# Convolution stage: products added in pairs on VectorE, the kernel row split before it is expanded, squares on ScalarE

**Trace summary.** How to read it: one execution, slowest core, us unless ns; L and a number is a source line. 1 busy time by engine, 2 the same in 40 slices (tenths; PEclk the granted TensorE clock), 3 DMA queues, 4 the chain that set the end, 5 groups by cost and what they waited for, 6 DMA issues and landing times.

```text
span 1438.3 us, 27281 instructions
## 1 busy us (share of the span) xinstructions
PE 1195.1 (83%) x8776; PEld 1054.9 (73%) x8777; DVE 722.8 (50%) x1957; ACT 458.7 (32%) x775; POOL 840.8 (58%) x623
## 2 busy tenths in 40 slices
PE   6764999999999999399999998499999999993000
PEld 5653999999999999278888887388887888882000
DVE  4673777676776776763333333922332333323663
ACT  3675233433342432211112221133333333331122
POOL 5787889887887882445322263943777573004781
PEclk9897999999999999599999999799999999997555
DMA  7786232232332300135433363435455543335884
GB/s 262 234 250 190 67 100 93 74 101 75 92 100 67 100 23 31 66 125 208 164 117 117 119 231 105 172 130 193 152 192 195 190 153 109 106 105 169 289 310 144
DMA packets 88768, 205.75 MB, mean 143 GB/s; under 512 B 10272, under 2 KB 10272, under 8 KB 88688
## 3 DMA queue, kind: packets, MB, share of 16 engines
q1 hardware_dynamic: 65904, 133.38, 28.1%
q0 software_dynamic: 18432, 62.93, 12.5%
q10 hardware_dynamic: 4352, 8.39, 1.8%
HBM read 129.08 MB, written 75.58 MB: 142 GB/s over the span
## 4 chain that ended last, share of the span: by engine, by line
PE 75%; DMA 7%; DVE 6%; POOL 4%; issue 3%; ACT 2%; SPq 1%; ACTq 1%; DVEq 0%; POOLq 0%
PE ps L674 23%; PE ps L559 18%; PE ps L626 11%; PE ps L573 8%; PE ps L641 6%; DMA out<-o_y 4%; DMA a_x<-in_x_segments 3%; PE ps L664 2%; POOL o_g L1325 2%; PE ps L517 2%; PE ps L546 2%; PE ps L656 1%; PE ps L612 1%; DVE r_t L1101 1%; ACT a_x L715 1%
## 5 line engine op out<-in xcount | busy, mean ns | idle before, releaser
L674 PE MATMUL ps<-e_ws,e_xTh 128*128 x640 | 212.2, 414 | 22.1 <-DVE e_h L1118 9.2
L559 PE MATMUL ps<-c_kvh,c_gh 128*128 128x256 f32 (+1 forms) x640 | 202.9, 317 | 8.5 <-issue 6.2
L559 PE MATMUL ps<-c_kvh,c_gl 128*128 128x256 f32 (+1 forms) x640 | 192.4, 301 | 0.0
L559 PE MATMUL ps<-c_kvl,c_gh 128*128 128x256 f32 (+1 forms) x640 | 192.4, 301 | 0.0
L1222 POOL TENSOR_TENSOR c_kvl<-c_kv,c_kvh 128x1152 fp32r<-128x1152 f32 x32 | 120.8, 3775 | 75.9 <-ACT c_kvh L733 70.5
L1259 POOL DMA_INDIRECT sorted_rows<-m_x,r_slot x64 | 66.1, 1033 | 154.9 <-DMA m_x<-x_rows 113.2
L1289 POOL TENSOR_TENSOR e_ws<-e_w,one 128x3072 fp32r<-128x3072 f32 x16 | 84.9, 5307 | 121.1 <-PE ps L674 91.4
L674 PEld LDWEIGHTS ps<-e_ws,e_xTh 128*128 128x128 f32 x640 | 117.1, 193 | 45.1 <-issue 23.7
L1201 POOL TENSOR_TENSOR c_kv<-c_kT 128x1024 f32<-128x1024 f32 x64 | 143.4, 2261 | 0.0
L1325 POOL DMA_INDIRECT o_g<-sorted_results,r_slot x64 | 65.9, 1029 | 127.7 <-SPq L329 109.1
L559 PEld LDWEIGHTS ps<-c_kvh,c_gh 128*128 128x128 f32 x640 | 124.3, 194 | 9.3 <-issue 6.7
(11 more groups left out here) (182 smaller groups left out, 2643.8 us busy)
## 6 DMA issues: line engine op xcount, KB each, us to landing
e_x<-sorted_rows SPq DMA_DIRECT2D x80, 256.0 KB, 2.6
sorted_results<-e_y SPq DMA_DIRECT2D x80, 256.0 KB, 2.0
a_x<-in_x_segments SPq DMA_DIRECT2D x32, 512.0 KB
c_kT<-in_ctx SPq DMA_DIRECT2D x32, 384.0 KB, 3.2
x_reversed<-a_x SPq DMA_DIRECT2D x64, 128.0 KB, 2.7
c_g<-kernel_reversed SPq DMA_DIRECT2D x32, 256.0 KB, 3.9
c_xr<-x_reversed SPq DMA_DIRECT2D x32, 256.0 KB
x_rows<-c_n SPq DMA_DIRECT2D x32, 256.0 KB, 2.0
```

What stands on the lines that cost most here:

```text
L559: last = nc.tensor.matmul(acc, a[:, u % 2, g], b[:, u % 2, m, lo:hi], start=(n == 0), stop=(n == 3 * (NC - c) - 1))
L674: last = nc.tensor.matmul(bank, a[:, c * P:(c + 1) * P], b, start=(n == 0), stop=(n == 3 * rows - 1))
```

**Timings so far.**

| | before |
|---|---|
| median of 3 runs, us | 1438.79 (1437.87 to 1440.0) |
| profiled execution, us | 1439.93 |
| span in its trace, us | 1438.3 |
| TensorE matmuls busy | 1195.1 us (83%) |
| VectorE busy | 722.8 us (50%) |
| ScalarE busy | 458.7 us (32%) |
| GpSimd busy | 840.8 us (58%) |
| TensorE's share of the chain that ended last | 75% |
| of it convolution L559, fold L573 | 18%, 8% |

**Task.**

```python
kv = jnp.einsum('bhil,bhjl->bijhl', k_, v_)
kv_f = jnp.fft.rfft(kv, n=fft_size)
kernel_f = jnp.fft.rfft(ssm_kernel, n=fft_size)
y = jnp.fft.irfft(kv_f * kernel_f, n=fft_size)[..., :L]
out = y + kv * D[None, None, None, :, None]
out = jnp.einsum('bijhl,bhil->bjhl', out, q_)
...
x = _layernorm(x + _L0_xattn_ref(ctx_2048, ctx_2048, x, L0_xattn_ssm_kernel, L0_xattn_D, 8), axis=-1)
```

**Modification.** VectorE adds the first two tiles of c_za of a chunk to the third and fourth (`halve`, one operation for two chunks), and the fold transposes six tiles for each chunk in place of eight. In c_zb the products of the second and third diagonal are made by three operations in place of four. VectorE's order within a head becomes: terms of chunk 0, low part of the next head's products, terms of chunk 1, first addition, residual and statistics of the previous head, terms of chunks 2 and 3, second addition. The kernel row is split into high and low once for all heads, before it goes to DRAM, and both parts are loaded expanded for each head; the split of c_g on ScalarE and GpSimd is gone. The squares in c_kv are made by ScalarE, where GpSimd made them.

```diff
@@ -87,10 +87,8 @@
 
     x_rows = x.rearrange("b n d -> (b n) d")
     x1r = nc.dram_tensor("x1_reversed", (B * N, D), F32).ap()
-    krev = nc.dram_tensor("kernel_reversed", (H, KW), F32)
-    krev_rows = krev.ap()
-
-    hankel = bass.AP(krev, 0, [[KW, H], [1, P], [1, L]])
+    krev = [nc.dram_tensor(f"kernel_reversed_{part}", (H, KW), F32) for part in ("high", "low")]
+    hankel = [bass.AP(t, 0, [[KW, H], [1, P], [1, L]]) for t in krev]
 
     x2r = nc.dram_tensor("x2_rows", (NT * P, D), F32).ap()
     x2s = nc.dram_tensor("x2_with_shared", (NT * P, D), F32).ap()
...
@@ -134,6 +130,9 @@
         XR = 4
         e_x = keep("e_x", [P, XR, D])
         o_b = keep("o_b", [P, 8, D])
+        o_rows = o_b[0:H].rearrange("h u d -> h (u d)")
+        p_kern, p_rev = o_rows[:, 0:L], o_rows[:, L:L + KW]
+        p_hi, p_lo = (o_rows[:, at:at + KW].bitcast(F32R) for at in (L + KW, L + 2 * KW))
 
         r_l, r_q, r_o1, r_o2 = (keep(f"r_v{i}", [P, NT * E]) for i in range(4))
         zeros = keep("zeros", [P, D])
...
@@ -168,7 +167,7 @@
 
         CR = 8
         c_xr = sbc("c_xr", [P, CR, D])
-        c_gl = sbc("c_gl", [P, 2, L], F32R)
...
@@ -177,9 +176,8 @@
 
         c_kv = sbc("c_kv", [P, 2, NC, KV])
         c_kvh = sbc("c_kvh", [P, 2, NC, KV], F32R)
-        c_kvl = sbc("c_kvl", [P, 2, NC, KV], F32R)
-        c_g = sbc("c_g", [P, 4, L])
-        c_gh = sbc("c_gh", [P, 2, L], F32R)
+        c_gh = sbc("c_gh", [P, 4, L], F32R)
+        c_gl = sbc("c_gl", [P, 4, L], F32R)
         c_kT = sbc("c_kT", [P, 4, NC, EXT * B])
         c_scope.close()
...
@@ -372,27 +372,30 @@
 
             def load_context(h, u, r):
                 wait(sp, c_kvd, h - 3)
+                wait(sp, c_sq, h - 3)
                 sp.dma_start(c_kT[:, u % 4].rearrange("p c w -> p (c w)"),
                              ctxT[bass.ds(h, 1)].rearrange("o p w -> (o p) w")).then_inc(ck_in[u % 4], 16)
-                wait(sp, c_gld, h - 3)
-                sp.dma_start(c_g[:, u % 4, :], hankel[bass.ds(h, 1)].rearrange("o m s -> (o m) s")
-                             ).then_inc(cg_in[u % 4], 16)
+                wait(sp, c_y, (h - 3) * 4)
+                for dst, rows in ((c_gh, hankel[0]), (c_gl, hankel[1])):
+                    sp.dma_start(dst[:, u % 4, :].bitcast(F32), rows[bass.ds(h, 1)].rearrange("o m s -> (o m) s")
+                                 ).then_inc(cg_in[u % 4], 16)
 
             def store_kernel(s, u, r):
                 if isinstance(s, int) and s == 0:
-                    sp.wait_ge(s_rev0, 1)
-                    sp.wait_ge(s_revd, 1)
-                    sp.dma_start(krev_rows, p_rev[:]).then_inc(s_krev, 16)
+                    sp.wait_ge(s_khi, 1)
+                    sp.dma_start(krev[0].ap(), p_hi.bitcast(F32)).then_inc(s_krev, 16)
+                    sp.wait_ge(s_klo, 1)
+                    sp.dma_start(krev[1].ap(), p_lo.bitcast(F32)).then_inc(s_krev, 16)
 
             def load_ahead(s, u, r):
 
                 h = s - (NSEG - AR) if isinstance(s, int) else -1
                 if 0 <= h < 4:
                     if h == 0:
-                        sp.wait_ge(s_krev, 16)
+                        sp.wait_ge(s_krev, 32)
                     load_context(h, h, 0)
 
-            pipelined(sp, NSEG, AR, [(load, 0), (load_constants, 5), (store_kernel, 7), (store, 7), (load_ahead, 8)])
+            pipelined(sp, NSEG, AR, [(load, 0), (load_constants, 5), (store, 7), (store_kernel, 7), (load_ahead, 8)])
             for u in range(4):
                 sp.wait_ge(x_out[u], 32 * NSEG // 4)
             after_attention(sp)
@@ -556,18 +559,18 @@
                     for m in range(NC - c):
                         g = slice((c + m) * P, (c + m + 1) * P)
                         for a, b in ((c_gh, c_kvh), (c_gh, c_kvl), (c_gl, c_kvh)):
-                            last = nc.tensor.matmul(acc, a[:, u % 2, g], b[:, u % 2, m, lo:hi],
+                            last = nc.tensor.matmul(acc, a[:, u % 4, g], b[:, u % 2, m, lo:hi],
                                                     start=(n == 0), stop=(n == 3 * (NC - c) - 1))
                             n += 1
                 last.then_inc(c_y, 1)
 
             def fold(h, u, c):
 
-                pe.wait_ge(c_z, h * 4 + (c + 1))
+                pe.wait_ge(c_s, h * 2 + (c // 2 + 1))
                 if c == 0:
                     wait(pe, c_ad, h - 1)
                 acc = ps[:, 6 + u % 2, c * P:(c + 1) * P]
-                terms = [c_za[:, c, d] for d in range(ND)]
+                terms = [c_za[:, c, d] for d in (0, 1, ND - 1)]
                 terms += [c_zb[:, c, d] for d in range(ND - 2)]
                 for n, z in enumerate(terms):
                     last = nc.tensor.matmul(acc, z, ident[:], start=(n == 0), stop=(n == len(terms) - 1),
@@ -577,7 +580,7 @@
             def conv_first(h, u, r):
                 pe.wait_ge(c_kvld, h + 1)
                 pe.wait_ge(c_kvlu, h + 1)
-                pe.wait_ge(c_gld, h + 1)
+                pe.wait_ge(cg_in[u % 4], (r * 2 + u // 4 + 1) * 32)
                 conv(h, u, 0)
 
             def chunk(c):
@@ -722,19 +725,28 @@
                 nc.scalar.activation(dst[:, u % 2, :, 0:W], src, ACT.Copy).then_inc(done, 1)
                 nc.scalar.activation(dst[:, u % 2, :, W:EXT * B], src[:, :, 0:EXT * B - W], ACT.Copy).then_inc(done, 1)
 
-            def g_high(h, u, r):
-                act.wait_ge(cg_in[u % 4], (r * 2 + u // 4 + 1) * 16)
-                wait(act, c_y, (h - 1) * 4)
-                nc.scalar.activation(c_gh[:, u % 2], c_g[:, u % 4], ACT.Copy).then_inc(c_ghd, 1)
+            def kernel_high(s, u, r):
+                if isinstance(s, int) and s == 0:
+                    act.wait_ge(s_rev0, 1)
+                    act.wait_ge(s_revd, 1)
+                    nc.scalar.activation(p_hi[:], p_rev[:], ACT.Copy).then_inc(s_khi, 1)
+
+            def squares(h, u, r):
+                act.wait_ge(ck_in[u % 4], (r * 2 + u // 4 + 1) * 16)
+                wait(act, c_kvhd, h - 1)
+                wait(act, c_kvld, h - 1)
+                wait(act, c_kvlu, h - 1)
+                nc.scalar.activation(c_kv[:, u % 2, :, 0:W], c_kT[:, u % 4, :, 0:W], ACT.Square).then_inc(c_sq, 1)
 
             def kv_high(h, u, r):
                 act.wait_ge(c_kvd, h + 1)
+                act.wait_ge(c_sq, h + 1)
                 wait(act, c_y, (h - 1) * 4)
                 nc.scalar.activation(c_kvh[:, u % 2], c_kv[:, u % 2], ACT.Copy).then_inc(c_kvhd, 1)
 
-            pipelined(act, NSEG, AR, [(normalise, 6), (exp, 1)])
+            pipelined(act, NSEG, AR, [(normalise, 6), (exp, 1), (kernel_high, 7)])
+            squares(0, 0, 0)
             kv_high(0, 0, 0)
-            g_high(0, 0, 0)
             after_attention(act)
 
             def but_first(step):
@@ -768,7 +780,7 @@
                 nc.scalar.activation(r_l[:, bass.ds(h * E, E)], ps[:, 1, 0:E], ACT.Copy).then_inc(r_lc, 1)
 
             pipelined(act, H, CR, [(copy_logits, 7), (but_first(kv_high), 1),
-                                    (but_first(g_high), 1), (copy_x2T, 6), (copy_q, 1), (c_normalise, 5)])
+                                    (copy_x2T, 6), (copy_q, 1), (c_normalise, 5), (but_first(squares), 0)])
 
             after_conv(act)
 
@@ -887,7 +899,12 @@
                 dve.wait_ge(s_rev, 1)
                 nc.vector.tensor_tensor(p_rev[:, L - 1:L], p_rev[:, L - 1:L], p_d[:], ALU.add).then_inc(s_revd, 1)
 
-            pipelined(dve, NSEG, AR, [(reverse_kernel, 6), (statistics, 4), (row_max, 0), (divide, 2)])
+            def kernel_low(s, u, r):
+                if isinstance(s, int) and s == 0:
+                    dve.wait_ge(s_khi, 1)
+                    nc.vector.tensor_tensor(p_lo[:], p_rev[:], p_hi[:].bitcast(F32), ALU.subtract).then_inc(s_klo, 1)
+
+            pipelined(dve, NSEG, AR, [(reverse_kernel, 6), (statistics, 4), (row_max, 0), (divide, 2), (kernel_low, 7)])
             after_attention(dve)
 
             def low(dst, bank, high):
@@ -910,21 +927,25 @@
                     ps[:, bank, KV_FAR:KV_MID].unsqueeze(1).to_broadcast([P, 2, W // 2]),
                     q[:, DH // 2 * B:EXT * B].rearrange("p (two w) -> p two w", two=2), ALU.mult)
 
-                for d in range(1, ND - 1):
-                    for a0, a1 in ((0, DH - d), (DH - d, DH)):
-                        to = (a0 + d) % DH * B
-                        last = nc.vector.tensor_tensor(zb[:, d - 1, to:to + (a1 - a0) * B],
-                                                       y[:, d // 2, d % 2, a0 * B:a1 * B], q[:, a0 * B:a1 * B], ALU.mult)
+                for a0, a1 in ((0, DH - 1), (DH - 1, DH)):
+                    to = (a0 + 1) % DH * B
+                    nc.vector.tensor_tensor(zb[:, 0, to:to + (a1 - a0) * B],
+                                            y[:, 0, 1, a0 * B:a1 * B], q[:, a0 * B:a1 * B], ALU.mult)
+
+                z2, y2 = zb[:, 1], y[:, 1]
+                for a0, n, to, apart in ((0, DH - 3, 2, W + B), (DH - 2, 2, 0, W + B), (DH - 3, 1, DH - 1, B)):
```

(47 more changed lines are left out.)

**Forecast.** The prediction took TensorE to bound the convolution stage, at about 13.25 us a head. From 1438.8 us it took 28 for fewer transposes, added 3 for waits and took 1 at the first head: 1413 us, range 1407 to 1425.

**After the run.** Run time went up by 2.1%.

The changed kernel took 1469.57 us (median of 4 runs, 1465.82 to 1470.35) against 1438.61 us for the kernel before in the same session: a ratio of 1.0206, 95% interval 1.0186 to 1.0227. It is slower by 31 us, where 1413 us was forecast.

The account below looks back on a forecast made before the run.

Parts of the forecast that it names:

- TensorE sets the pace, and six transposes in place of eight save 0.87 us a head: Convolution stage: TensorE busy 417.8 of 424 us; two fewer transposes for each of four chunks take 0.87 us from a head.
- The 28 us for the stage: Convolution stage: the time saved over 32 heads by the fewer transposes on TensorE, at 0.87 us a head.
- It fits, but the order is tight: VectorE in the convolution stage: work a head rises from 9.4 to about 10.5 us, against 12.4 for TensorE.
- 3 us in all for the waits: Convolution stage: loss allowed because terms of chunk 2 finish just when TensorE wants the next head; 0.1 us a head.
- The allowance of 0.1 us a head: Convolution stage: TensorE's expected wait for VectorE's tight order at the next head's start, 3 us in all.
- What leaves GpSimd does not move the end, since GpSimd has slack: Convolution stage: Hankel split and squares leave GpSimd, which has 331.2 us of work; no gain beyond perhaps 1 us.
- The doubled loads: Convolution stage: twice the Hankel bytes, on DMA queues busy a quarter of the time; claimed not to move the end.
- 1 us saved at the first head: Start of the convolution stage: perhaps 1 us gained, as the split stood ahead of the first multiplication.
- The way to the other side: Convolution stage: VectorE's longer chain holds each next head back 1.3 us; 13.7 us a head, kernel 1452; slower given 0.05.

**Why the prediction was wrong.**

The main cause: the change brought VectorE's two operations that read both operands from SBUF, the low part c_kvl and the new addition, into the time in which GpSimd reads SBUF for its products, and there each waits until GpSimd's instruction is over. In the middle of the stage VectorE's half of c_kvl takes 2.40 us instead of 1.36 and the first addition of a head 1.26 instead of 0.69. Both stand on the loop from one head's first chunk to the next, which is 13.78 us long; without these 1.61 us it would, by this sum, be 12.17, shorter than TensorE's own 12.4 us. With GpSimd's products cut to 8 columns and VectorE's order unchanged, a head took 12.42 us and the kernel 1427.1 us (0.990 of the kernel before), where the changed kernel took 1469.6 (1.021). With all work kept and only GpSimd's products held back until the addition was made, the addition took 0.69 us and c_kvl 2.11, 0.86 us less together; a head took 12.93 us, 0.85 less, and the kernel 1436.8 us (0.998).

- TensorE sets the pace, and six transposes in place of eight save 0.87 us a head: right for TensorE. A chunk's fold fell from 0.87 to 0.66 us, and where GpSimd didn't disturb VectorE a head lost 0.83 us of its 13.25. The 28 us for the stage were too many all the same: with the products cut short the stage took 413.3 us from the first convolution to the last instead of 431.0, 17.7 less. The first eight heads took 12.4 to 12.7 us before the change, by the starts of GpSimd's c_kvl, and not 13.25, and with the products cut short these heads together took as long as before (99 us against 100).
- "It fits, but the order is tight", with terms of chunk 1, addition, residual and terms of chunk 2 done some 6 us after chunk 1, and 3 us in all for the waits: the step that failed. These were done 7.2 us after chunk 1. The terms of chunk 1 stood 0.84 us behind a c_kvl that took 2.40 us, and the addition took 1.26 us where the sum had 0.68. With the products cut short the same work was done 5.9 us after chunk 1, so the 6 us hold where GpSimd's products are out of the way. The prediction priced VectorE's operations by rows in which GpSimd stood elsewhere or paid for the meeting: c_kvl stood in VectorE's 9.4 us of work with its length before, 1.36 us, when it started 0.04 us ahead of GpSimd's, and the addition was taken for 0.68 us by the residual's, which reads one operand from PSUM. The allowance of 0.1 us a head became 1.4 us over the 12.4 of TensorE.
- What leaves GpSimd does not move the end, since GpSimd has slack: the slack did not protect VectorE. GpSimd's products started 5.05 us behind the start of its c_kvl before the change and 2.64 us behind it after, because that c_kvl no longer waited for VectorE's (2.68 us instead of 3.86) and because the split of the Hankel tile (1.28 us) had left the queue; VectorE's c_kvl, moved behind the terms of chunk 0, then started 0.10 us behind the first product. That the work taken from GpSimd made the meeting is not shown, as no run put it back alone: the Hankel split, which reads two operands from SBUF as well, would have stood at that place for about as long as the first product (1.28 us against 1.26). The doubled loads show in no wait of TensorE: both of its idle times in a head ended with VectorE.
- 1 us saved at the first head: a wait was left out. The stores of the split kernel row wait on SyncE's queue for ScalarE and VectorE, and a load of x behind them left 8.6 us late; the first convolution started 6.7 us later. With these stores put behind the last load it started at 131.2 us instead of 139.8 (133.1 before the change), and the kernel took 1461.8 us. Ahead of the first convolution the granted clock was 0.81 in the changed kernel and 0.89 with the late stores; two traces at a like clock, 0.88 with the stores in place and 0.87 with late stores, differ by 4.7 us, and this much is shown for the wait.
- The way to the other side, VectorE's chain as the pacemaker at 13.7 us a head: this happened, at 13.78, but of the residual, the waits and the additions that it named only the addition had a part in it (0.57 us); c_kvl, with 1.04, it did not name, and that its figure comes so near is chance. With the residual put back last a head still took 13.77 us, because the addition then met nearly all of GpSimd's second product and took 2.5 us.

The Trainium skill, in "SBUF — State Buffer", section "Who interferes with whom", says that a VectorE instruction with two SBUF inputs contends with a GpSimd instruction that reads SBUF, and one with at most one SBUF input, outside the two-port modes, does not. The traces agree: the multiplication of 128x512 by the query, with one operand in PSUM, takes 0.68 to 0.69 us under GpSimd's products as without them. The same page, in "SBUF: two separate sides", says that whichever starts first has the pair for the whole instruction and the other waits. The traces agree with that in both directions, 2.40 us for VectorE when GpSimd was 0.10 us ahead, and 3.86 us for GpSimd when VectorE was 0.04 us ahead.

What stays open: how much of the 31 us each of the two operations costs alone. The reorderings of VectorE moved the meeting from one to the other, and holding back GpSimd's products shortened both. Part of the 4.9 us behind the stage is open too: from the last convolution to the end the traces of the changed kernel and its variants show 875.1 to 880.6 us, where the kernel before shows 874.2.

**What to carry to other kernels.**

Before work is moved onto VectorE, mark which of its operations read two operands from SBUF, and lay them beside GpSimd's instructions in the timeline: the price is the undisturbed length plus what is left of GpSimd's instruction, and when GpSimd's next long read starts can matter more than how much slack GpSimd has: holding the products back made the kernel 33 us faster. A group whose mean rises on one engine while the same group falls on the other, as c_kvl did here, points to that. A store that waits for computed data must not stand in a DMA queue ahead of loads that set the pace.

**What the runs showed of the hardware.**

Where both read two operands from SBUF, VectorE and GpSimd give way to each other at the boundaries of instructions. With GpSimd 0.10 us ahead, VectorE's c_kvl took 2.40 us: about 1.05 of waiting for GpSimd's product of 128x512, which takes 1.26 alone, and 1.35 of its own. GpSimd's next product then waited in its turn, so that the two products took 4.77 us; with nothing in their way they took 3.60. So the engine that waits gets its turn between two instructions that stand back to back on the other, and the length of the single instruction sets the wait: with c_kvl put back ahead of the terms of chunk 0 the addition took 2.11 us, as it met the product of 128x1024, which takes 2.25 to 2.37 us alone. The wait shows as the length of the instruction and not as idle time, so the busy share of an engine that waits rises: from the first convolution to the last VectorE showed 382 us of work, and with GpSimd's products cut short and the same operations on VectorE 343 us.
